# The causal mask of the maximum pass, moved from TensorE products into VectorE's maximum

**Profile.** One profiled execution on the slowest core, in us unless ns is written; L12 is line 12 of the kernel. 1 busy time (PEld: TensorE's weight loads), 2 busy tenths in 40 slices (PEclk: granted clock), 3 DMA queues, 4 the chain that ended last, 5 costly groups with the idle time before them and its releaser, 6 DMA issues.

```text
span 1305.1 us, 23121 instructions
## 1 busy us (share of the span) xinstructions
PE 1163.6 (89%) x7608; PEld 833.0 (64%) x7608; DVE 1015.5 (78%) x2649; ACT 708.8 (54%) x1249; POOL 707.4 (54%) x882
## 2 busy tenths in 40 slices
PE   3578999999899999999989999999999659999996
PEld 2256676666666666666666666666666347887885
DVE  5277789888888889898888888798878366777776
ACT  2125665656555555666555665556656435555553
POOL 4435555555546455555545565555553236677674
PEclk9789999999999999999999999999999869999999
DMA  2768777786777686777867776868761111122111
GB/s 62 161 174 177 181 165 194 168 195 182 158 185 166 168 186 181 175 187 165 194 160 192 186 154 179 189 175 180 183 157 48 51 55 44 51 59 68 51 51 49
DMA packets 111943, 186.17 MB, mean 143 GB/s; under 512 B 24432, under 2 KB 66768, under 8 KB 108752
## 3 DMA queue, kind: packets, MB, share of 16 engines
q1 hardware_dynamic: 106192, 158.47, 50.3%
q10 hardware_dynamic: 5632, 26.22, 8.0%
HBM read 44.63 MB, written 38.27 MB: 64 GB/s over the span
## 4 chain that ended last, share of the span: by engine, by line
PE 55%; DVE 24%; POOL 5%; ACT 4%; SPq 4%; issue 4%; DMA 3%; ACTq 0%; DVEq 0%; POOLq 0%
PE psum L1170 8%; PE psum L1131 6%; PE psum L1153 6%; DVE turned L864 6%; PE psum L1114 5%; DVE nm L883 5%; PE psum L1110 4%; SPq L485 3%; PE psum L1206 3%; PE psum L1208 3%; PE psum L1207 3%; DMA qs<-low 3%; PE psum L1135 2%; DVE nm L878 2%; POOL probs L591 2%
## 5 line engine op out<-in xcount | busy, mean ns | idle before, releaser
L702 ACT ACTIVATE probs<-psum 128x512 f32<-128x512 f32 x640 | 374.0, 595 | 242.8 <-PE psum L1153 171.0
L883 DVE TENSOR_REDUCE nm<-psum 128x1 f32<-128x512 f32 (+2 forms) x768 | 354.7, 505 | 51.7 <-PE psum L1135 50.0
L1153 PE MATMUL psum<-qs,ks 122*128 122x512 f32 (+3 forms) x1024 | 325.5, 379 | 8.2 <-ACT probs L702 7.8
L575 POOL TENSOR_TENSOR turned<-turned 128x512 f32<-128x512 f32 x128 | 163.4, 1276 | 294.3 <-DVE turned L864 294.0
L1131 PE MATMUL psum<-ks,qs 120*128 120x512 f32 (+3 forms) x1024 | 274.7, 331 | 39.2 <-DVE nm L883 22.4
L1131 PEld LDWEIGHTS psum<-ks,qs 120*128 120x128 f32 x1024 | 185.0, 193 | 72.7 <-DVE nm L883 30.5
L864 DVE TENSOR_TENSOR turned<-psum,table 128x1024 f32<-128x1024 f32 x128 | 156.6, 1223 | 74.9 <-PE psum L1114 28.5
L1153 PEld LDWEIGHTS psum<-qs,ks 122*128 122x128 f32 x1024 | 172.4, 194 | 50.2 <-issue 32.1
L580 POOL TENSOR_TENSOR low<-turned,high 128x1024 fp32r<-128x1024 f32 x64 | 151.7, 2370 | 91.2 <-ACT high L696 91.2
L591 POOL TENSOR_SCALAR_AFFINE_SELECT probs<-probs 128x256 f32<-128x256 f32 (+1 forms) x384 | 173.2, 482 | 0.0
L605 POOL TENSOR_TENSOR qs<-probs,ks 128x512 fp32r<-128x512 f32 x96 | 123.8, 1290 | 85.9 <-ACT ks L778 84.2
(11 more groups left out here) (170 smaller groups left out, 1830.2 us busy)
## 6 DMA issues: line engine op xcount, KB each, us to landing
ks<-high SPq DMA_DIRECT2D x256, 128.0 KB, 2.6
qs<-high SPq DMA_DIRECT2D x256, 128.0 KB, 3.3
content_rows<-high SPq DMA_DIRECT2D x64, 256.0 KB, 2.8
ks<-low SPq DMA_DIRECT2D x128, 128.0 KB, 4.9
qs<-low SPq DMA_DIRECT2D x128, 128.0 KB, 3.4
qs<-content_rows ACTq DMA_DIRECT2D x64, 192.0 KB
ks<-content_rows ACTq DMA_DIRECT2D x64, 192.0 KB
content_rows<-low SPq DMA_DIRECT2D x32, 256.0 KB, 3.3
```

The lines of the kernel that those rows point to most:

```text
L575: pool.tensor_tensor(out=turned[:, k, 0, :], in0=turned[:, k, 0, :], in1=turned[:, k, 1, :], op=ALU.add).then_inc(s_rot, 1)
L702: act.activation(probs[:, (u // 2) % 2, PS * (u % 2) + k, :], psum[:, 4 + m % 2, :], ACT.Exp, scale=SCALE).then_inc(s_exp, 1)
L883: a = dve.tensor_reduce(nm[:, g % 2, qt, h:h + 1], psum[:, MAX_BANKS[(SB * c + m) % 3], c0:c0 + (qt + 1) * P], AX.X, ALU.max, negate=True)
L1153: a = pe.matmul(psum[:, 4 + m % 2, c0:c0 + w], ks[0:STACK_ROWS + 2, s, kt * P:kt * P + P], qs[0:STACK_ROWS + 2, s, kt * P:T], start=True, ...
```

**Starting point.**

- Median of 3 runs: 1318.04 us
- The profiled execution: time, span: 1306.79 us, 1305.1 us
- TensorE (PE) busy in the span: 1163.6 us (89%)
- VectorE (DVE) busy: 1015.5 us (78%)
- ScalarE (ACT) busy: 708.8 us (54%)
- GpSimd (POOL) busy: 707.4 us (54%)
- Chain that ended last: PE 55%, DVE 24%, POOL 5%, ACT 4%
- Granted TensorE clock, mean: 0.975

**Reference program.**

```python
scores = jnp.einsum('bhqd,bhkd->bhqk', q, k) * scale
causal = jnp.tril(jnp.ones((Tx, Tx), dtype=bool))
scores = jnp.where(causal[None, None], scores, jnp.float32(-jnp.inf))
attn = jax.nn.softmax(scores, axis=-1)
out = jnp.einsum('bhqk,bhkd->bhqd', attn, v)
```

**Modification.** No mask product is made any more. The mask tile is now 512 columns wide, zero except for its last 128 columns, which hold the triangle. For every head and query tile one fused VectorE operation reads the scores from PSUM and the end of the mask tile from SBUF, adds them, writes the sums back to the same place in PSUM, and puts the maximum out. The step with two query tiles of equal width, one reduction before, becomes two operations. The maxima come out without negation, which the two small operations that split them now do. A routing buffer (`equal`) becomes a view of another (`chosen8`) to make room.

```diff
-        maskb = sb("maskb", [P, 2, P], bf16)
+        maskb = sb("maskb", [P, T], bf16)
...
-        equal = sb("equal", [P, NT, NG * NG])
+        equal = chosen8[:, :, 0:NG * NG]
...
-            pool.affine_select(out=maskb[:, :, :], in_=maskb[:, :, :], compare_op=ALU.is_ge, fill=HIDDEN, base=0,
-                               pattern=[[0, 2], [-1, P]], channel_multiplier=1).then_inc(s_const, 1)
+            pool.affine_select(out=maskb[:, T - P:], in_=maskb[:, T - P:], compare_op=ALU.is_ge, fill=HIDDEN, base=0,
+                               pattern=[[-1, P]], channel_multiplier=1).then_inc(s_const, 1)
...
-                        if k == PS - 1:
-
-                            a = dve.tensor_reduce(nm[:, g % 2, 1, 2 * (u % 2):2 * (u % 2) + 2],
-                                                  psum[:, MAX_BANKS[(SB * c + m) % 3], :].rearrange("p (a c) -> p a c", a=2), AX.X, ALU.max, negate=True)
-                        else:
-                            for i, qt, c0 in MAX_STEPS[k]:
-                                h = 2 * (u % 2) + i
-                                a = dve.tensor_reduce(nm[:, g % 2, qt, h:h + 1], psum[:, MAX_BANKS[(SB * c + m) % 3], c0:c0 + (qt + 1) * P],
-                                                      AX.X, ALU.max, negate=True)
+                        for i, qt, c0 in MAX_STEPS[k]:
+                            h, w = 2 * (u % 2) + i, (qt + 1) * P
+                            scores = psum[:, MAX_BANKS[(SB * c + m) % 3], c0:c0 + w]
+                            a = dve.tensor_tensor_reduce(out=scores, in0=scores, in1=maskb[:, T - w:], scale=1.0, scalar=LEAST,
+                                                         op0=ALU.add, op1=ALU.max, accum_out=nm[:, g % 2, qt, h:h + 1])
                         a.then_inc(s_mxr, 1)
...
-                        dve.tensor_copy(nmx[:, u % 2, :, 0, :], nm[:, u % 2, :, :]).then_inc(s_nmh, 1)
+                        dve.tensor_scalar(nmx[:, u % 2, :, 0, :], nm[:, u % 2, :, :], -1.0, None, ALU.mult).then_inc(s_nmh, 1)
...
-                        dve.tensor_tensor(nmx[:, u % 2, :, 1, :], nm[:, u % 2, :, :], nmx[:, u % 2, :, 0, :].bitcast(f32),
-                                          ALU.subtract).then_inc(s_nms, 1)
+                        dve.scalar_tensor_tensor(nmx[:, u % 2, :, 1, :], nm[:, u % 2, :, :], -1.0,
+                                                 nmx[:, u % 2, :, 0, :].bitcast(f32), ALU.mult, ALU.subtract).then_inc(s_nms, 1)
...
-                            pe.matmul(psum[:, MAX_BANKS[(SB * c + m) % 3], c0:c0 + w], qs[0:STACK_ROWS, s, qt * P:qt * P + P],
-                                      ks[0:STACK_ROWS, s, 0:w], start=n == 0, stop=False)
-                        scores = psum[:, MAX_BANKS[(SB * c + m) % 3], :].rearrange("p (n k) -> p n k", n=NT)
-                        diagonal = scores[:, 3:4, :] if k in (0, 2) else scores[:, 2:4, :] if k in (1, 3) else scores[:, 1:4:2, :]
-                        pe.matmul(diagonal, identb[:, :], maskb[:, 0:diagonal.shape[1], :], start=False, stop=True).then_inc(s_mx, 1)
+                            a = pe.matmul(psum[:, MAX_BANKS[(SB * c + m) % 3], c0:c0 + w], qs[0:STACK_ROWS, s, qt * P:qt * P + P],
+                                          ks[0:STACK_ROWS, s, 0:w], start=True, stop=True)
+                        a.then_inc(s_mx, 1)
```

More of the change, by code:

```diff
@@ L26 @@
 TAKEN = 3e38
+LEAST = -3e38
 MAX_STEPS = (((0, 3, 0),), ((0, 2, 0), (0, 0, 384)), ((1, 3, 0),), ((1, 2, 0), (1, 0, 384)),
@@ L250, in mla_moe_kernel @@
         ident = sb("ident", [P, P])
-        identb = sb("identb", [P, P], bf16)
-        maskb = sb("maskb", [P, 2, P], bf16)
+        maskb = sb("maskb", [P, T], bf16)
         lower = sb("lower", [P, NG, NG])
@@ L323, in mla_moe_kernel @@
         s_const = sem("constants_made")
-        CONSTS = 5
+        CONSTS = 4
         s_ones = sem("stack_ones_made")
@@ L550, in _ @@
             pool.memset(ident[:, :], 0.0).then_inc(s_zero, 1)
-            pool.memset(identb[:, :], 0.0).then_inc(s_zero, 1)
-            pool.memset(maskb[:, :, :], 0.0).then_inc(s_zero, 1)
+            pool.memset(maskb[:, :], 0.0).then_inc(s_zero, 1)
             pool.memset(lower[:, :, :], 0.0).then_inc(s_zero, 1)
             pool.memset(mhalf[:, :], -0.5).then_inc(s_const, 1)
[L555 to L558, removed]
-            pool.affine_select(out=maskb[:, :, :], in_=maskb[:, :, :], compare_op=ALU.is_ge, fill=HIDDEN, base=0,
-                               pattern=[[0, 2], [-1, P]], channel_multiplier=1).then_inc(s_const, 1)
+            pool.wait_ge(s_zero, 3)
+            pool.affine_select(out=ident[:, :], in_=ident[:, :], compare_op=ALU.not_equal, fill=1.0, base=0,
+                               pattern=[[-1, P]], channel_multiplier=1).then_inc(s_const, 1)
+            pool.affine_select(out=maskb[:, T - P:], in_=maskb[:, T - P:], compare_op=ALU.is_ge, fill=HIDDEN, base=0,
+                               pattern=[[-1, P]], channel_multiplier=1).then_inc(s_const, 1)
             pool.affine_select(out=lower[:, :, :], in_=lower[:, :, :], compare_op=ALU.is_ge, fill=1.0, base=0,
                                pattern=[[-1, NG], [1, NG]], channel_multiplier=0).then_inc(s_zero, 1)
-            pool.wait_ge(s_zero, 5)
+            pool.wait_ge(s_zero, 4)
             pool.memset(ks[ROPE_ROWS:P, :, :].bitcast(f32), 1.0).then_inc(s_ones, 1)
```

**Effect.** New time over old: 1.0113, so slower.

The kernel became slower: 1331.9 us, median of 4 runs (1327.9 to 1339.06), against 1318.42 us before. The ratio is 1.0113 with a 95% interval of 1.0067 to 1.0159. The profiled execution took 1327.9 us, its span is 1326.2 us.

A forecast was written before the change was run, and what follows sets the result against it. TensorE was taken to bound attention, then VectorE: about 55 us leave TensorE, VectorE gains at most 19 us plus 51 us, and over half of the 55 is handed back, leaving about 20 us gain: 1298 us, range 1262 to 1340.

The forecast's parts named there:

- the side that was given a chance of 0.34: Whole kernel: slower than before the change, chance 0.34; faster by over 0.3% had 0.56, within 0.3% had 0.1.
- TensorE as the tighter engine, with 55 us that leave it as a gain: Attention part: TensorE busy 280.36 of 300 us, VectorE 256.08; removing 640 mask products takes about 55 us off TensorE.
- The addition itself is nearly free: VectorE's fused maxima: a two-input operation on 512 elements took 690 ns against 684 for the reduction.
- Write-back and accumulator at 50 ns for each of 1,024 operations: VectorE's fused maxima: writing scores to PSUM and putting out the maximum, estimated without a measured price, adds 51 us.
- at most 19 us for the split: VectorE's double reduction becomes two of 256 elements, 832 ns for 683, 128 times: at most 19 us more.
- VectorE becomes the tighter engine and hands back over half of TensorE's 55 us: Attention part: VectorE goes from about 85% to 90% or more busy, which returns over half of TensorE's saving.
- The other side: Attention part: fused operations slower by 100 ns or more each (102 us), VectorE without idle time, near 1335 us; slower: 0.34.

The follow-up runs named there:

- the change with idle products: The change plus three products per sequence, result never read, ahead of TensorE's wait for the rotated low query rows: 1327.28 us, 1.0104 to the kernel before.

**Why the prediction was wrong.**

The forecast was a gain of 20 us, 1298 us; measured were 1331.9 us against 1318.42 us before, ratio 1.0113 (1.0067 to 1.0159). The time lay in the range given, 1262 to 1340 us, on the side that was given a chance of 0.34.

**The main cause.** Taking the mask products off TensorE gave nothing back, so that VectorE's longer maxima were all loss. With the fused operations put in and TensorE's mask products left where they were, the kernel took 1326.38 us against 1314.11 us before (1.0101, 1.0067 to 1.0135). The change is that kernel without the products, and it stands at 1.0113. With the products taken away alone, and plain reductions kept on VectorE, it took 1339.49 us (1.0184). Each half of the change costs time by itself.

**The step that failed: TensorE as the tighter engine, with 55 us that leave it as a gain.** It was read from busy time: 280 of 300 us on TensorE, 256 on VectorE. But both engines work through one plan in order and wait for each other and for data in turn, and a shorter TensorE mostly waited longer. Its busy time did fall, by about 2.7 us in each of the 16 sequences of attention that kept the full clock. The time of such a sequence fell by less: from 59.59 us to 58.57 with plain reductions on VectorE (one sequence), and from 60.15 to 59.61 with the fused operations (one sequence). As an estimate that is 9 to 16 us in all, and not 55.

**What took even that back: the clock.** The prediction put nothing for it. TensorE reaches its waits sooner without the mask products and stands longer in them, and in such waits its granted clock fell from full (1.00) to half (0.50). With the products taken away alone, the wait for the DMA that moves the rotated rows of the queries rose from 12.6 to 32.1 us, and the time spent at half clock in attention from about 17 to 130 us. At the lower clock the same 371 products of a sequence kept TensorE busy 55.92 us in place of 53.61. Three products per sequence that nobody reads, put ahead of that wait in this kernel, took 15.5 us off (1339.49 to 1323.99 us) and half clock down to 55 us. In the change half clock came to 74 us, and to 34 us with the mask products put back.

**"The addition itself is nearly free".** Nearly right: 707 ns for 512 elements in place of 684, 571 for 384 in place of 550.

**Write-back and accumulator at 50 ns for each of 1,024 operations, and at most 19 us for the split: 70 us on VectorE.** The mechanism was right in part: the accumulated maximum is put out by an instruction of its own, 140 ns, most of which overlaps other operations in the records. What the write to PSUM costs by itself no run separates. The size was 49.5 us in all, the split included. The split alone, tried with plain reductions, cost nothing that shows (1333.51 us against 1339.49, intervals overlapping).

**VectorE becomes the tighter engine and hands back over half of TensorE's 55 us.** Right in part. The time of the change does go by VectorE's length: with its fused operations cut to 128 columns each, the kernel took 1303.93 us, and with three products a sequence that nobody reads at TensorE's wait as well 1283.56 us; at full width with these products it took 1327.28 us. The balance was wrong, because there were not 55 us to set against it.

**The other side: 100 ns or more for each operation, VectorE out of idle time, near 1335 us.** The time came near that by luck. The operations cost 48 ns each, and VectorE kept idle time: it was busy 54 to 55 us of the 60 to 64 us of a sequence.

**What stays open.** The parts don't add: 1.0% for VectorE's alone, 1.8% for TensorE's alone, 1.1% for both. Time at half clock was 74 us with the fused operations and 120 us with plain reductions of the same columns in their place, so that the two halves act on each other, but how the 13 us of the change split was not settled. Nor was it why the products that nobody reads brought nothing in the change itself, though they took half clock from 74 to 24 us there (1.0113 to 1.0104). VectorE's longer maxima are one candidate. Another is that with them a small VectorE operation started while one of GpSimd's ran in every whole sequence, and took 1.3 to 1.9 us in place of 0.17. In the change as made this happened six times, and its sequences at full clock took 60.85 to 61.18 us with such a meeting and 59.61 (one sequence) without. The time of the added products themselves is a third. Writing the small operation with two inputs, which was to end the meetings, did not end them (1335.54 us).

**What to carry to other kernels.**

Where two engines with about 85 and 93% busy time feed each other through a few banks, work taken from one and put on the other has no price that the busy shares can give: price the added work in full, and the removed work by what a kernel without it takes. Before taking work off TensorE, look at what it will wait for next and how long: a longer wait there halved the clock here for 3.5 to 11 us, and three products a sequence that nobody reads, put in that wait, gave back 15.5 of the 25 us lost. Shorten one engine's operations (here 128 columns for the full width) to see how far the time follows.

**What the runs showed of the hardware.**

The clock fell to half behind idle stretches of TensorE such as the 2.32 us in front of a DMA shown above, and the falls inside attention lasted from about 3.5 to 11 us, while TensorE was already busy again. The length of the idle stretch alone did not decide it. In the same trace TensorE stood idle for 2.37 us in front of the same DMA, and the granted clock stayed full:

```profile
790.03 0.47 PE L1126 MATMUL psum<-ks,qs 120*128 120x512 f32 x1 [2.37 <-DMA qs<-low]
```

```profile
787.00:790.00 3.00, 0.66 (x6) 0.46 (x4) 1.66 (x10) 1.81 (x3) 2.18 (x4) 1.00 0.69 156
790.00:793.00 3.00, 2.97 (x20) 2.75 (x20) 2.32 (x5) 1.99 (x5) 2.37 (x1) 1.00 0.49 110
```

A small VectorE operation took about nine times its length when it met GpSimd. In the change with idle products, VectorE and GpSimd at one place (start, length, engine, line):

```profile
486.02 1.54 DVE L884 TENSOR_SCALAR nmx<-nm 128x16 fp32r<-128x16 f32 x1
```

```profile
485.15 2.38 POOL L579 TENSOR_TENSOR low<-turned,high 128x1024 fp32r<-128x1024 f32 x1 [1.23 <-ACT high L695]
```

The negation of 16 columns takes 1.54 us where it takes 0.17 elsewhere, and ends at 487.56, just behind GpSimd's operation (487.53). This happened once in every whole sequence there; before the change the cast at the same place did it three times in all (once 1.85 us, ending at 360.00 behind GpSimd's 359.97, in a sequence that took 61.51 us at full clock where most took 59.6). In that sequence TensorE had also waited 1.97 us for the moved rows just before, so that the meeting is not shown to be the whole of the 1.9 us. The Trainium skill says in "SBUF — State Buffer" (section "Who interferes with whom") that copies, casts and one-input scalar operations in their fast form contend with GpSimd for a shared pair of ports and that the later one waits for the whole instruction of the other; the ends above agree. It also says that a VectorE operation with two inputs in SBUF contends with a GpSimd operation that reads SBUF, and the two-input negation, still 488 ns on the mean, agrees.
